# Graph propagation on one core: 25 node tiles in chunks of 4, 4, 4, 4, 3, 3, 3 in place of 4, 4, 4, 4, 4, 4, 1

**Trace summary.** The page is one execution under the profiler, slowest core; times in us unless marked ns, Lnnn a source line. Parts: engine busy times, 40 slices in busy tenths (PEclk is TensorE's granted clock), DMA queues, the critical chain, the costliest instruction groups (busy, mean ns, idle before and its releaser), DMA issues.

```text
span 1159.3 us, 32668 instructions
## 1 busy us (share of the span) xinstructions
PE 925.1 (80%) x12003; PEld 694.9 (60%) x12003; DVE 977.1 (84%) x1333; ACT 584.9 (50%) x1423; POOL 771.1 (67%) x548
## 2 busy tenths in 40 slices
PE   4887668877999999999999667777787448875886
PEld 3665547776444444444444467777677438874885
DVE  8987989998677777777766779999999889997996
ACT  6332128887110111101111377777777449995997
POOL 1008888888888888888888789988985014551554
PEclk9989795555999999999999788898988769997999
DMA  7663215565354555545550187777775398645763
GB/s 160 138 154 75 46 30 190 197 205 163 106 142 130 150 147 147 141 129 149 150 128 2 40 319 269 268 269 271 267 270 193 106 407 299 235 141 178 238 233 111
DMA packets 88339, 202.68 MB, mean 175 GB/s; under 512 B 38549, under 2 KB 52213, under 8 KB 88255
## 3 DMA queue, kind: packets, MB, share of 16 engines
q1 hardware_dynamic: 72045, 186.32, 47.3%
q10 hardware_dynamic: 2465, 13.60, 5.2%
q0 software_dynamic: 13744, 1.59, 4.0%
HBM read 144.71 MB, written 56.19 MB: 173 GB/s over the span
## 4 chain that ended last, share of the span: by engine, by line
PE 35%; DVE 32%; issue 17%; ACT 11%; ACTq 2%; DMA 1%; DVEq 1%; POOL 0%; SPq 0%; POOLq 0%
PE ps L1949 23%; ACT arena L750 7%; DVE arena L1122 4%; PE ps L1901 3%; DVE arena L1131 2%; PE ps L1729 2%; DVE arena L1213 2%; ACTq L750 2%; DVE arena L1136 2%; DVE h_room L1136 1%; DVE arena L1337 1%; DVE hl_room L1365 1%; DVE base_room L1365 1%; ACT arena L724 1%; DMA arena<-oht_table 1%
## 5 line engine op out<-in xcount | busy, mean ns | idle before, releaser
L660 POOL DMA_INDIRECT w_table<-wpa,slot_i x425 | 668.7, 1573 | 210.0 <-issue 210.0
L1949 PE MATMUL ps<-arena,hl_room 125*128 125x500 f16 (+1 forms) x1750 | 345.9, 353 | 4.2 <-DVE hl_room L1401 2.9
L1949 PEld LDWEIGHTS ps<-arena,hl_room 125*128 125x128 f16 x1750 | 155.4, 97 | 166.6 <-issue 6.6
L820 ACT ACTIVATE part_room<-ps 128x500 f16<-128x500 f32 (+1 forms) x70 | 37.8, 542 | 296.5 <-PE ps L1949 296.5
L1706 PE MATMUL ps<-arena 125*128 125x128 f16 (+1 forms) x1300 | 138.0, 235 | 59.7 <-ACT arena L724 53.9
L680 POOL TENSOR_TENSOR xs_room<-xs_room,arena x100 | 91.3, 913 | 128.0 <-ACT arena L764 118.4
L1710 PE MATMUL ps<-arena 125*128 (+1 forms) x1300 | 133.2, 203 | 0.0
L724 ACT ACTIVATE arena<-ps 128x384 f32<-128x384 f32 x325 | 130.3, 505 | 5.8 <-PE ps L1710 4.0
L1706 PEld LDWEIGHTS ps<-arena 125*128 125x128 bf16 x1300 | 90.1, 104 | 64.5 <-ACT arena L724 52.2
L1729 PE MATMUL ps<-arena 125*128 125x64 f16 x2600 | 94.0, 195 | 39.0 <-ACT arena L750 24.0
L1414 DVE SCALAR_TENSOR_TENSOR part_room<-ps,part_room 128x500 f16<-128x500 f32 (+1 forms) x70 | 43.6, 622 | 87.1 <-ACT part_room L820 86.5
(11 more groups left out here) (297 smaller groups left out, 1634.7 us busy)
## 6 DMA issues: line engine op xcount, KB each, us to landing
hl_room<-slot_rows SPq DMA_DIRECT2D x25, 832.0 KB
arena<-slot_rows SPq DMA_DIRECT2D x25, 832.0 KB
arena<-ohs_table SPq DMA_DIRECT2D x25, 832.0 KB, 6.2
arena<-oht_table SPq DMA_DIRECT2D x50, 416.0 KB, 3.9
hl_room<-in_edge_attr_dram ACTq DMA_DIRECT2D x17, 750.0 KB
ohs_table<-xs_room SPq DMA_DIRECT2D x25, 448.0 KB, 2.8
arena<-ohd_table SPq DMA_DIRECT2D x13, 832.0 KB, 17.6
h_room<-lane_rows SPq DMA_DIRECT2D x50, 208.0 KB, 4.2
```

What stands on the lines that cost most here:

```text
L660: pool.indirect_dma_start(w_table, bass.IndirectOffsetOnAxis(slot_i[:, u:u + 1], 0), wpa[:, u], None).then_inc(S[f"w_out{g % 2}"], 16)
L1949: last = pe.matmul(ps[:, c, 0:w], hl[0:P, u, s, :], adj[:, s, c * CH * P:c * CH * P + w], start=(s == 0), stop=(s == T - 1))
```

**Starting point.**

| | us |
|---|---|
| time, median of 3 runs | 1159.91 |
| lowest and highest | 1159.39, 1161.97 |
| the profiled execution's span | 1159.3 |
| TensorE matmuls (PE), busy | 925.1 (80%) |
| VectorE (DVE), busy | 977.1 (84%) |
| ScalarE (ACT), busy | 584.9 (50%) |
| GpSimd (POOL), busy | 771.1 (67%) |
| mains of the propagation (PE, L1949, 1750 of them), busy | 345.9 |
| their stretch of the span | 286.3 to 648.8 |

**Task.**

```python
def _L0_gnn_ref(feat, edge_src, edge_dst):      # K = 10, ALPHA = 0.1
    deg = jax.ops.segment_sum(jnp.ones_like(edge_dst, dtype=feat.dtype), edge_dst, num_segments=n)
    norm = jnp.power(jnp.clip(deg, 1.0, None), -0.5)[:, None]
    feat_0 = feat
    h = feat
    for _ in range(K):
        msg = h[edge_src] * norm[edge_src]
        agg = jax.ops.segment_sum(msg, edge_dst, num_segments=n)
        h = (1.0 - ALPHA) * (agg * norm) + ALPHA * feat_0
    return h

h = jnp.maximum(_layernorm(x, axis=-1), 0.0)
x = x + _L0_gnn_ref(h, src, dst)
...   # three more layers: edge attention, a weighted mean with two linear maps, gated sums
```

**Change tried.** The chunks get explicit ends, and every place that worked out a chunk's start and width from a fixed size of 4 takes them from the list. The number of chunks stays 7, and so do the order of the work and the number of matmuls.

```diff
-        CHUNKS = [(a, min(a + CH, T)) for a in range(0, T, CH)]
+        ENDS_AT = [0, 4, 8, 12, 16, 19, 22, T]
+        CHUNKS = list(zip(ENDS_AT, ENDS_AT[1:]))
+        assert len(CHUNKS) == NCH and max(b - a for a, b in CHUNKS) <= CH
+
+        def width(c):
+            return CHUNKS[c][1] - CHUNKS[c][0]
...
-                w = min(CH, T - CH * c) * P
+                w = width(c) * P
                 act.activation(part[:, n % 2, 0, 0:w], ps[:, c, 0:w], ACT.Copy, scale=1 / PSCALE).then_inc(S["part_high"], 1)
...
-                    k = min(CH, T - CH * c)
-                    t = slice(CH * c, CH * c + k)
+                    k = width(c)
+                    t = slice(*CHUNKS[c])
...
-                iteration(K0 - 2, {NCH - 3: (0, CH * (NCH - 3)), NCH - 1: (CH * (NCH - 3), T)}, rest_of_last)
+                iteration(K0 - 2, {NCH - 3: (0, ENDS_AT[NCH - 3]), NCH - 1: (ENDS_AT[NCH - 3], T)}, rest_of_last)
...
-                    for k in range(min(CH, T - CH * c)):
+                    for k in range(width(c)):
...
-                        w = min(CH, T - CH * c) * P
+                        at, w = CHUNKS[c][0] * P, width(c) * P
                         pe.wait_ge(S["mains_taken"], n + (c + 1))
                         for s in range(T):
-                            if c == 0 and s % CH == 0:
-                                if s == CH * (NCH // 2) and not first:
+                            if c == 0 and s in ENDS_AT:
+                                if s == ENDS_AT[NCH // 2] and not first:
                                     combine(n + (-1), (u + 1 + NCH - 1) % 2, NCH - 1)
-                                pe.wait_ge(S["hl_ready"], n + (s // CH + 1))
-                            last = pe.matmul(ps[:, c, 0:w], hl[0:P, u, s, :], adj[:, s, c * CH * P:c * CH * P + w],
+                                pe.wait_ge(S["hl_ready"], n + (ENDS_AT.index(s) + 1))
+                            last = pe.matmul(ps[:, c, 0:w], hl[0:P, u, s, :], adj[:, s, at:at + w],
                                              start=(s == 0), stop=(s == T - 1))
...
-                            pe.wait_ge(S["pair_low"], -(-b // CH))
+                            pe.wait_ge(S["pair_low"], sum(e[0] < b for e in CHUNKS))
```

**Outcome.** The kernel now needs 1.4% less time.

The changed kernel takes 1146.03 us (median of 4 runs, 1142.96 to 1146.91) against 1160.09 us before (4 runs, 1159.39 to 1161.97): a ratio of 0.9863 with a 95% interval of 0.9845 to 0.9881, 14.1 us less.

The account below looks back on a forecast made before the run. TensorE was taken to set the propagation stage's pace; closing about 1.04 us at nine boundaries (9.4 us), less 1 us for dearer 375-column matmuls, gave 1151.5 us, range 1148.5 to 1157.0.

Parts of the forecast that it names:

- The gap closes nearly whole: At iteration boundaries, the last chunk covers VectorE for about 4.05 us against a 1.04 us wait, so TensorE's gap nearly vanishes.
- About 1.04 us at each boundary: TensorE's waits where one propagation iteration passes into the next: 0.19 us plus 0.85 us at two turns, weights hardly anything.
- Nine boundaries alike: Each of nine boundaries between propagation iterations was taken to lose about 1.04 us, 9.4 us in all.
- Same columns, three chunks of 12.15 us either way, 1 us off for a dearer matmul: Propagation matmuls: 375 columns take about 0.162 us, leaving TensorE's total unchanged; 1 us deducted in case they cost more.
- The last iteration gains nothing: Last propagation iteration: VectorE and ScalarE need 5.97 us a chunk, above TensorE's 5.5; tail changes well under 1 us.
- The stated way to slower: VectorE stalls TensorE at narrow chunks by about 0.7 us twice an iteration, giving 1163 us; chance of slower 0.07.

**Why the prediction had the cause right and the size too small.**

**The main cause.** TensorE, which sets the pace of the ten propagation steps, stood still for 1.54 us at each ordinary step's end, because the last chunk, of one tile, covered only 1.55 us of VectorE's work, and VectorE, working in order, had one-hots in front of that chunk's sums. Making the last three chunks equal gives 3.99 us of cover. An iteration fell from 36.13 to 34.59 us, and nothing but TensorE is left on its chain of waits. That VectorE's order was the cause was tested without touching the chunks: moving one set of one-hots from chunk 4 to chunk 1 took the kernel from 1162.7 to 1152.8 us, moving one set from chunk 1 to chunk 4 took it to 1182.2 us (one run), and on the changed kernel the first move altered nothing beyond the noise (0.9861 of before, against 0.9863 for the change alone). The first move left 0.35 us or more of waits in an iteration; the even chunks leave none.

**"The gap closes nearly whole": right.** With the change no wait of TensorE is left at an ordinary boundary; VectorE there waits 0.39 us for TensorE.

**"About 1.04 us at each boundary": too small; this is the step that failed.** The forecast took the two idle times printed for TensorE, 0.85 us at the turn of the narrow chunk and 0.19 us at the turn before it, for the whole loss, and put a third wait, for the weights of the last node tile, at nothing. An ordinary boundary cost 1.54 us: the iteration took 36.13 us, and 34.59 us once the waits were gone, with as many columns and turns. At the boundary of 574 to 583 us the kernel before shows where the missing 0.5 us were. The twelve mains ahead of the 0.85 us wait are printed with 2.70 us in the timeline; in the chain twelve of them last 2.54 us, and the third wait stands behind such twelve:

```profile
580.18 2.54 PE ps L1949 x12
582.72 0.04 issue
582.76 5.67 PE ps L1949 x26
```

Idle time is counted from the modelled end of the last matmul, 0.16 us later than the moment at which the next could have followed it. So each wait costs 0.16 us more than is printed, and the first two cost 1.36 us. The third is printed with 0.04 us and costs 0.20 us: one main starts 0.41 us behind the one before it, where 0.21 us is usual in this stretch. Together that is 1.56 us, the measured loss within 0.02 us. The boundary ahead of it (540 to 547 us) has the same loss in four printed waits, 0.19, 0.19, 0.41 and 0.09 us. Over eight ordinary boundaries the forecast left out 4.0 us.

**"Nine boundaries alike": wrong for the last.** Behind chunk 4 of the last boundary VectorE has no one-hots, but two operations of 1.24 us each that prepare the last iteration. The wait printed there before was 1.68 us, not 0.85. From the first turn of the iteration ahead of it to ScalarE's step on the second chunk behind it, the kernel before took 36.91 us (588.43 to 625.34) and the changed one 34.71 us (575.18 to 609.89): 2.20 us saved, against 1.54 us at an ordinary one.

**"Same columns, three chunks of 12.15 us either way, 1 us off for a dearer matmul": the equality was right, the price of the narrow matmul was misread, and the 1 us was not needed.** The forecast's 0.062 us for a matmul of 125 columns is 1.55 us over 25, and 1.55 us ends with the modelled length of the last one, 219 ns by this row:

```profile
L1949 PE MATMUL ps<-arena,hl_room 125*128 125x125 f16 x25 | 1.6, 219 | 0.0
```

The other 24 spacings take 1.33 us, so a narrow matmul follows the one before after 0.055 us. One of 500 columns does so after 0.211 us, and one of 375 after 0.160 us (3.99 us for 25), on the straight line between the two. Three chunks of three take 11.97 us, and two full ones and the narrow one 2 x 5.29 + 1.39 = 11.97 us as well. The clock had no part in it: the granted clock was 1.00 from 291.2 to 640 us before and from 289.9 to 633 us after. The Trainium skill, in TensorE: Matmul & The Clock Gate, section Back-to-back issue gap, gives columns/2.4 + 2.5 ns for an isolated matmul at full clock and says that it under-counts narrow ones in a stream with weight loads and over-counts wide ones. Worked out from that page, an estimate is 0.159 us for 375 columns, 0.211 for 500 and 0.055 for 125. The trace agrees with the formula at all three widths, in a stream with a weight load for each matmul, and shows neither the under-count nor the over-count.

**"The last iteration gains nothing": wrong by 1.45 us.** From ScalarE's step on its second chunk to the last transposes it took 36.00 us before (625.34 to 661.34) and 34.55 us after (609.89 to 644.44). Both kernels with a last chunk of one tile and moved one-hots took 36.04 us or 36.05 us, and the changed kernel with moved one-hots 34.56 us, so it goes with the widths. The operations are as many, on as many tiles; what changed is a small VectorE operation that ran into GpSimd's work in five passes of seven before and in one after, as the last section shows.

**The sum.** In the profiled executions the boundaries saved 14.5 us (eight times 1.54 and 2.20 at the last), the last iteration 1.45 us, and the first turn of the stage came 0.9 us earlier: its mains began 0.55 us earlier, and the rest is fewer of them at the lower clock (granted 0.50, the 1.2 GHz level, from 286.3 to 291.0 us before and from 285.8 to 289.7 us after). From the next layer's first matmul to the end the profiled execution of the changed kernel took 489.7 us, that of before 487.0 us, so 2.7 us went back there. The three kernels with moved one-hots took 486.9 to 488.0 us over that stretch, which does the same work in all five; no cause for its spread was tested. Against the forecast's saving of 8.4 us, the boundaries gave 5.1 us more than the 9.4 us put on them, the 1 us taken off was not lost, and the last iteration's 1.45 us came by luck, from a rhythm that the forecast does not mention.

**The stated way to slower** (VectorE falling behind at chunks of 4 us) did not happen. On a three-tile chunk with one-hots VectorE spends 3.96 us (560.88 to 564.84), against 4.17 us from chunk to chunk on TensorE; it fits, with little to spare (the pass ahead of it took 4.33 us, 556.55 to 560.88), and the pass behind it has no one-hots.

**What to carry to other kernels.**

Where the engine that sets the pace waits once per round, compare the length of the round with the sum of its pieces, in the chain of waits: printed idle times start at the modelled end of the last matmul, and here two of them showed 1.04 us of a loss of 1.54 us. For the same reason a group's printed time divided by its count is not the spacing of its matmuls: 1.55 us over 25 gave 0.062 us, and they follow each other after 0.055 us. A remainder chunk at the end of a round was a poor place for a small piece here, since the engine that follows had the least cover just when the next round depended on it; spreading the remainder over the last chunks costs no column and gave 14 us here. The same wait can be closed from the other side, by keeping optional work of the following engine away from the round's last chunks (9.9 us here).

**What the runs showed of the hardware.**

The same VectorE operation on 125 x 4 numbers took 0.17 to 0.22 us or 0.54 to 0.59 us, by where it fell against GpSimd's scatters, which follow each other every 1.49 us. Timeline of before in the last iteration (L660 is the scatter, L1494 the operation):

```profile
639.30 1.19 POOL L660 DMA_INDIRECT w_table<-wpa,slot_i  x1 [0.30 <-issue]
...
639.89 0.57 DVE L1494 TENSOR_SCALAR mean<-mean 125x4 f32<-125x4 f32 x1
...
645.27 1.18 POOL L660 DMA_INDIRECT w_table<-wpa,slot_i  x1 [0.30 <-issue]
...
645.85 0.57 DVE L1494 TENSOR_SCALAR mean<-mean 125x4 f32<-125x4 f32 x1
```

And of after:

```profile
612.40 1.19 POOL L665 DMA_INDIRECT w_table<-wpa,slot_i  x1 [0.30 <-issue]
612.54 0.17 DVE L1499 TENSOR_SCALAR mean<-mean 125x4 f32<-125x4 f32 x1
...
616.87 1.19 POOL L665 DMA_INDIRECT w_table<-wpa,slot_i  x1 [0.30 <-issue]
618.10 0.17 DVE L1499 TENSOR_SCALAR mean<-mean 125x4 f32<-125x4 f32 x1
...
623.07 1.18 POOL L665 DMA_INDIRECT w_table<-wpa,slot_i  x1 [0.30 <-issue]
623.66 0.57 DVE L1499 TENSOR_SCALAR mean<-mean 125x4 f32<-125x4 f32 x1
```

The long ones begin 0.58 to 0.59 us into a scatter in these rows, and end with it, within 0.03 us (639.89 + 0.57 and 639.30 + 1.19); the one that begins 0.14 us into a scatter, and the one that begins behind it, are short. Before, a pass of the last iteration took 5.97 us with the delay in it, four times 1.49, so every pass met a scatter at the same point: five of seven operations were long, also in both kernels that kept the narrow chunk. With the change two passes of 5.56 us went by unhindered, one was hit, and the passes over three tiles left that rhythm: one of seven was long. Four delays of 0.40 us would be 1.6 us, about the 1.45 us that the last iteration saved. That the scatter holds VectorE up is read from the rows, and no run took the scatters away.

The Trainium skill, in SBUF — State Buffer, section SBUF: two separate sides, says that VectorE and GpSimd share a port pair as an exclusive lock: whichever starts first, a GpSimd operation or a VectorE operation in a two-port mode or with two inputs in SBUF, holds it for its whole instruction. No run shows whether the operation here is in such a mode. The ends of the long operations agree with the page; the operation of 0.17 us that ran 0.14 us into a scatter does not, so in these rows the scatter holds this operation up only in its later part.
